# A two-layer graph network on one core: the row norms of the node update go from VectorE to ScalarE

### What does this kernel compute?

```python
def ssp(v): return softplus(v) - log(2)
agg = segment_sum(h[idx_j] * Wij, idx_i, num_segments=n_atoms)
out = ssp(agg @ w_o1 + b_o1) @ w_o2 + b_o2          # layer 0, per node
x = _layernorm(x + out, axis=-1)                    # (x - mean) / sqrt(var + 1e-5)
xw = x @ W                                          # start of layer 1, per node
msg = xw[src] * (dinv[src] * dinv[dst])[:, None]
```

### What does the change do?

ScalarE computes each normed row as `rstd * x + offset`, with the scale and the bias of each row, in four activations per batch; they stand between abs and relu and the copy of the turned x. VectorE computes `offset = -mean * rstd` for the four tiles of a batch in one operation, at the place where it normed the rows. Its wait for an earlier batch's norm moves ahead of the residual.

```diff
+    offset = [work[:, 11632 + 4 * s:11636 + 4 * s] for s in range(2)]
...
+            def norm_rows(q, s, turn):
+                act.wait_ge(x1_stored[s], 16 * turn + 16)
+                act.wait_ge(x_turned, free(q))
+                act.wait_ge(offset_put, ready(q, 0))
+                for t in range(tiles_of(q)):
+                    last = nc.scalar.activation(xn[s][:, D * t:D * t + D], x_sum[s][:, D * t:D * t + D], ACT.Identity,
+                                                bias=offset[s][:, t:t + 1], scale=rstd[s][:, t:t + 1])
+                last.then_inc(normed, 1)
...
                 if at[1]:
                     abs_relu(at[1][0])
+                if at[0]:
+                    norm_rows(*at[0])
                 if at[-1]:
                     copy_x(at[-1][0])
...
+                dve.wait_ge(normed, free(q))
+                dve.sem_inc(waited, 1)
                 dve.wait_ge(out_made, ready(q, 2))
...
-                dve.wait_ge(normed, free(q))
-                dve.sem_inc(waited, 1)
                 for t in range(tiles_of(q)):
                     last = nc.vector.bn_aggr(pair[s][:, t, :], stats[:, t, :])
...
-            def norm_rows(q, s, turn):
-                dve.wait_ge(x1_stored[s], 16 * turn + 16)
-                dve.sem_inc(waited, 1)
-                dve.wait_ge(x_turned, free(q))
-                dve.sem_inc(waited, 1)
+            def offsets(q, s):
+                n = tiles_of(q)
                 dve.wait_ge(rooted, 2 * q + 2)
-                for t in range(tiles_of(q)):
-                    last = nc.vector.tensor_scalar(xn[s][:, D * t:D * t + D], x_sum[s][:, D * t:D * t + D], pair[s][:, t, 0:1],
-                                                   rstd[s][:, t:t + 1], ALU.subtract, ALU.mult)
-                last.then_inc(normed, 1)
+                nc.vector.scalar_tensor_tensor(offset[s][:, 0:n], pair[s][:, 0:n, 0], -1.0, rstd[s][:, 0:n], ALU.mult,
+                                               ALU.mult).then_inc(offset_put, 1)
...
                 if at[0]:
-                    norm_rows(*at[0])
+                    offsets(*at[0][:2])
```

More of the change, by code:

```diff
@@ L1759, in node_update @@
         parts_added = sem("earlier_sums_added")
+        offset_put = sem("row_offsets")
         x_in = [sem("x_loaded0"), sem("x_loaded1")]
```

### What does the profiler show before the change?

One profiled execution on the slowest core, in us unless ns is written; L12 is line 12 of the kernel. 1 busy time (PEld: TensorE's weight loads), 2 busy tenths in 40 slices (PEclk: granted clock), 3 DMA queues, 4 the chain that ended last, 5 costly groups with the idle time before them and its releaser, 6 DMA issues. The chain is left out here.

```text
span 6906.5 us, 153075 instructions
## 1 busy us (share of the span) xinstructions
PE 5687.6 (82%) x42297; PEld 4100.2 (59%) x42297; DVE 5342.3 (77%) x14341; ACT 3562.7 (52%) x5610; POOL 4974.0 (72%) x5121
## 2 busy tenths in 40 slices
PE   7787877888777777777777777696999999999995
PEld 6565555555555565555555555485666666666664
DVE  7777777777777888888888888697777777777776
ACT  2555555555555555555555555354444444444444
POOL 4577777777777777777777777665777777777775
PEclk6656666556666788888778878698999999999997
DMA  4222222221122344444333334396222222222224
GB/s 133 80 86 84 86 87 82 57 57 56 57 57 57 110 119 119 121 118 121 96 95 105 105 117 121 136 325 206 76 75 75 74 75 75 75 75 75 74 76 136
DMA packets 520800, 683.25 MB, mean 99 GB/s; under 512 B 240862, under 2 KB 386318, under 8 KB 519281
## 3 DMA queue, kind: packets, MB, share of 16 engines
q1 hardware_dynamic: 307436, 347.66, 17.6%
q0 software_dynamic: 176768, 311.96, 15.2%
q10 hardware_dynamic: 36340, 21.10, 1.1%
HBM read 447.99 MB, written 232.24 MB: 98 GB/s over the span
## 5 line engine op out<-in xcount | busy, mean ns | idle before, releaser
L1604 POOL DMA_INDIRECT msg_tab<-big x3224 | 3182.9, 987 | 1063.9 <-issue 1052.3
L2401 POOL DMA_INDIRECT big<-y_parts,big x1520 | 1492.5, 982 | 548.2 <-issue 496.3
L2486 ACT CAST big<-ps 128x980 bf16<-128x980 f32 x852 | 831.7, 976 | 1135.7 <-PE ps L2430 1129.5
L2539 DVE TENSOR_SCALAR big<-big,dstF 128x441 bf16<-128x441 f16 (+1 forms) x3408 | 1032.0, 335 | 311.0 <-PE ps L2430 308.5
L2445 PE MATMUL ps<-big 128*128 128x384 bf16 x6958 | 1267.6, 325 | 0.0
L1324 ACT CAST big<-ps 128x512 bf16<-128x512 f32 x403 | 236.3, 586 | 1563.0 <-DMA msg_tab<-big 1559.2
L2445 PEld LDWEIGHTS ps<-big 128*128 128x128 bf16 x6958 | 620.5, 97 | 366.7 <-issue 1.0
L1132 PE MATMUL ps<-big 2*128 2x512 bf16 x806 | 324.7, 492 | 572.4 <-ACT big L1308 572.1
L1140 PE MATMUL ps<-big 128*128 128x128 f32 x3224 | 705.2, 389 | 8.0 <-DVE big L1383 1.6
L1140 PEld LDWEIGHTS ps<-big 128*128 128x128 f32 x3224 | 638.2, 293 | 17.0 <-ACT big L1319 14.5
L1419 DVE TENSOR_REDUCE big<-big 128x8 f32<-128x784 f32 x403 | 628.8, 1560 | 0.0
(11 more groups left out here) (295 smaller groups left out, 10804.1 us busy)
## 6 DMA issues: line engine op xcount, KB each, us to landing
big<-msg_tab SPq DMA_DIRECT2D x158, 630.5 KB, 5.8
big<-in_edge_attr SPq DMA_DIRECT2D x403, 128.0 KB
msg_tab<-big POOLq DMA_INDIRECT x3224
big<-msg_tab SPq DMA_DIRECT2D x61, 485.0 KB, 4.1
msg_tab<-big SPq DMA_DIRECT2D x97, 291.0 KB
big<-msg_tab SPq DMA_DIRECT2D x36, 727.5 KB, 6.0
big<-y_parts,big POOLq DMA_INDIRECT x1520
big<-h_parts SPq DMA_DIRECT2D x403, 48.0 KB
```

Source lines behind the costliest of these rows:

```text
L1604: nc.gpsimd.indirect_dma_start(out=m.msg_tab[:, :], out_offset=bass.IndirectOffsetOnAxis(ap=sidx[s][:, j:j + 1], axis=0), in_=row[s][:, j, ...
L2401: nc.gpsimd.indirect_dma_start(out=m.grow[s][:, 3 * D * j:3 * D * j + 3 * D], out_offset=None, in_=m.y_parts[:, :], in_offset=bass.Indirec ...
L2486: nc.scalar.copy(m.cnt[h][:, :, SLOTS * i:SLOTS * i + SLOTS].rearrange("p h (a w) -> p h a w", a=2), ps_cnt[i % 2][:, :, 0:SIDE * HALF].re ...
L2539: last = nc.vector.tensor_scalar(hot_cols(i, t), m.iota_half[:, 0:width_m[t]], 512.0 * h, m.dstF[:, bass.ds(at, 1)], ALU.add, ALU.is_equal)
```

### What were the times without the change?

| | |
|---|---|
| median of three runs | 6897.44 us |
| the profiled execution | 6908.25 us, its span 6906.5 us |
| busy, whole span | PE 5687.6, DVE 5342.3, POOL 4974.0, ACT 3562.7 us |
| row norms of the node update (L2237) | 98 of them, on VectorE, from 4484.4 to 4743.7 us of the span, median 356 ns |
| busy in 4600 to 4640 us | PE 37.53, DVE 37.97, ACT 23.62, POOL 24.03 us |

### What did the forecast say?

In the node update, VectorE (37.0 us busy of 40) and TensorE (36.8) were taken as nearly full and waiting in order for ScalarE; 1.0 us more per batch over about 24 batches, +24 us, gave 6921 us, range 6902 to 6937.

### Did it help?

The edit cost 0.83% of the run time.

The kernel after took 6954.35 us (median of six runs, 6946.79 to 6962.46), the kernel before 6895.26 us (six runs). The ratio is 1.0083, with a 95% interval of 1.0073 to 1.0093. By the two medians it is 59 us slower, and 17 us beyond the upper end of the forecast range.

A forecast was written before the change was run, and what follows sets the result against it.

The forecast's parts named there:

- The main cause, foreseen: Node update: four norms on ScalarE, some 1.6 us, ahead of the copy of turned x and exp and ln, delay both.
- Direction and mechanism of that stage: Node update: slower (chance 0.75 by over 0.2%), as in-order VectorE and TensorE wait longer for ScalarE.
- Waited for already: Node update, one step: TensorE already idle 0.45 us for the copy, VectorE 0.41 us for ln.
- The size per step: Node update: 0.6 to 1.5 us more per batch, likeliest 1.0, over about 24 batches.
- the sum: Node update only: about 24 batches at 0.6 to 1.5 us, +15 to +36 us, +24 in the middle.
- Which wait carries it: Node update: TensorE's wait for the copy (0.45 us) and VectorE's for ln (0.41 us) both decide, given side by side.
- The step that failed: Outside the node update: no change counted; the whole +24 us came from its batches.
- The rival, VectorE's load sets the step and 34 us are saved: Node update: ScalarE's waits close up, 1.4 us per batch saved, giving 6864 us; faster by over 0.2% had chance 0.11.

### Why was the prediction wrong?

The kernel after is 59 us slower (6895.26 to 6954.35 us), by two causes. The larger, 32.3 us in the profiled executions, was foreseen: ScalarE does the four row norms ahead of results that others need. The other, 22.9 us, was not: the change moved VectorE's code for the next stage.

**The main cause, foreseen: where ScalarE does the norms.** The four activations add 1.64 us to ScalarE's step, ahead of the copy of turned x and of the exp and ln of the softplus. The node update grew by 32.3 us over its 24 steps (10.79 to 12.13 us a step). With the norms at the end of ScalarE's step, and the code of the later stage in its old place, the growth was gone: 251.9 us from the first residual addition to the last, against 258.9 in the kernel before and 289.6 with only the code put back. That kernel took 6896.94 us, 0.9988 of the kernel before. VectorE's one other change, an earlier place for one of its waits, is in that kernel too. So the loss comes neither from that, nor from ScalarE's extra work or its contention as such; it comes from ScalarE's order.

**Direction and mechanism of that stage: right.** The forecast was that VectorE, an engine 37.0 us busy of 40, would not turn its relief into time, because both it and TensorE work in order and would wait longer for ScalarE. VectorE's waits for ln grew from 6.4 us in 5 places to 69.3 us in all 25 (68.6 with only the code put back), and its busy time in the stage fell from 238.8 to 199.3 us. One premise was weaker than it looked. "Waited for already" was read from one step, and over the stage it held for TensorE, which waited for the copy 22 times, but VectorE had waited for ln in only 5 of 25 steps. What mattered was that it came to wait in every one.

**The size per step: a little low, and in part luck.** The estimate was 1.0 us more a step, 24 us in all, in a range of 0.6 to 1.5. It measured 1.35 us, 32.3 us in all. By TensorE's own time the stage grew in two parts. Its wait for the copy went from 19.5 to 40.9 us, 0.9 us a step, which is what the estimate was about. Its busy time for the same matmuls went from 237.2 to 248.5 us, about 0.5 us a step, for which the sum had no term. The granted clock of the stage fell from 0.99 to 0.95 of full speed meanwhile, and ten matmuls that take 1.00 us took 1.81 at 0.50, shortly behind such a wait. How much of the 11.3 us is the clock was not tried.

**Which wait carries it: named as a pair, and they are unequal.** The prediction put TensorE's wait for the copy of turned x and VectorE's wait for ln side by side. With the norms behind the copy, but still ahead of exp and ln, TensorE waited only 23.9 us for the copy, and yet the stage gave back only 3.7 us; two executions with the norms ahead of the copy differ by 1.6 us themselves (291.2 and 289.6). With the norms behind exp and ln as well it gave back 21.3 us more, and behind the scaling of y and its high part another 12.7 us. In this order of moves the late start of exp and ln costs most, the late scaling of y with its high part comes second, which the prediction did not name at all, and the copy costs least. Other orders of moving them were not tried.

**The step that failed: that nothing changes outside the node update.** The sum ended with that stage. But the edge stage behind it, whose source is untouched, lost 22.9 us (2031.3 to 2054.2 us from first gather to last). This is the term that carried the time past the upper end of 6937 us. Without it the kernel took 6935.65 us, inside the range, 30.8 us more than the kernel before beside it (6904.86). The change shortens VectorE's code by 171 instructions, all branches counted, and so moves the edge loop to another place in the instruction stream. VectorE then stops for 1.9 us once in each round, 20 times in 1,800 us, right behind the first instruction of the loop's body. TensorE is the full engine there (busy 2000.1 of 2031.3 us before) and waits 17.3 us for it, where it had waited for nothing. With the 4.3 us by which its own busy time grew, that is nearly the whole loss. The proof runs both ways. With 171 never executed instructions put into an untaken branch, the stage was 2030.6 us again. With 85 such instructions in the kernel before, which gives the same placement up to a multiple of 256 and changes nothing that is executed, the stop came back, the stage took 2051.0 us, and the kernel 1.0024 of its time (1.0015 to 1.0034), 17 us more.

The instruction queue shows one more packet a round, 8 where there were 7: 166 against 147 in 1,800 us, and 147 with the code back, 166 with the code moved. So VectorE most likely stops for instructions that come late. That the loop's head now lies just ahead of a block's end, so that the next block is asked for too late, is a guess from the place of the stop and from these counts; the boundary itself is in no row. The Trainium skill, page "Runtime: NRT & Kernel Launch", section "Instruction fetch mechanics", says that a taken branch whose target isn't in the two-page window forces a fetch of that page before execution goes on. The stop near the start of each round agrees with it, but the kernel before takes the same branch in every round and shows no such stop outside its waits for TensorE, so this rule alone doesn't tell the two kernels apart. The same section speaks of blocks of 16 KiB or 256 instructions. The packets of the queue that changed here are 1.67 MB over 204, about 8 KB each, and 7 of them make a round in the kernel before, which is no whole number of such blocks; where the two differ, the measurement decides.

**The rival, VectorE's load sets the step and 34 us are saved: refuted.** Even with the norms at the end of ScalarE's step, the stage gained only 7 us on the kernel before (258.9 to 251.9 us). VectorE was busy 33.0 us less, and waited 34.1 us for ln instead of 6.4. That fits the forecast that it can't use the time set free. TensorE was busy 237.5 of the 251.9 us, as long as in the kernel before, and in one full stretch 39.5 us of 40, with all DMA engines busy. What sets the step there, TensorE, the DMA engines or a wait for ScalarE that is left, was not tried.

### What carries over to other kernels?

Before work moves to an engine with idle time, ask what that engine would do next and who waits for it: with the same four activations moved from VectorE to ScalarE, the stage grew by 31 us with them in one place of ScalarE's step and shrank by 7 us with them at its end. Set such work behind the results that others already wait for, even if they wait for them only now and then. And when a change alters the length of an engine's program, compare the later loops of both traces for stops that no instruction explains: the long loop here lost 1% of its stage by its place alone, and filler in an untaken branch showed it in one run.

### What did the runs show of the hardware?

- Instructions that are never executed can have a price, by the place that they give to later code. Eighty-five of them in an untaken branch ahead of a 661-instruction loop cost 17 us of 6905, by a 1.9 us stop of VectorE in each of its 20 rounds; each round then fetched 8 instruction packets in place of 7.
- The same stop is in the kernel after, and 171 such instructions took it away, for 6935.65 us beside a kernel before of 6904.86, a ratio of 1.0040 where it had been 1.0083.
- TensorE's granted clock can pass on a delay. Shortly behind a wait of 1.73 us it fell from 1.00 to 0.50 for about 3 us, and ten matmuls took 1.81 us that take 1.00 at full speed. Over the stage it was 0.95 where it had been 0.99, and TensorE was busy 248.5 us with the matmuls that had taken 237.2.
- A wait can shrink without the time following: TensorE's wait for the copy went from 39.7 to 23.9 us when the copy was moved ahead of the norms, and the stage only from 289.6 to 285.9 us.
